# An attention front half rebuilt in float32: residual through the output projection, variance as a quadratic form, row-tiled keys and values

### What is the reference?

```python
h = emb_weight[o]                                   # o: hash of neighbouring ids; rows of 64
h = einsum('btd,md->btm', h, proj_weight) * scale   # 64 -> 256: the residual h
h = h + attn(layernorm(h), W_qk, W_v, W_out, b_out, conv)
h = h + ffn(layernorm(h), w_gate, w_up, w_down)
# attn: 8 heads, q and k of 64, v of 32
dots = einsum('bhid,bhjd->bhij', q, k) * 64 ** -0.5
attn = softmax(dots + bias)                         # bias: by clipped distance
out  = einsum('bhij,bhjd->bhid', attn, v) @ W_out + b_out
```

### What does the change do?

The front goes to float32 throughout, and the splits into halves disappear. Four things are different:

- The gathered rows are transposed as they are into `eT`, kept for four groups. The residual h is no longer computed ahead of attention: the output projection's accumulation in PSUM opens with `eT` times the projection `pt` (scale folded in), and the bias `b_out` is added with the result. GpSimd's bias addition and ScalarE's two copies of h per group go.
- The variance of h is e C e for a row e of the embedding, with a 64 x 64 matrix C from the fold: one small matmul per sequence, a product and a sum on VectorE in place of four statistics and four aggregations per group.
- Keys and values are products of 64 rows in float32, two at a time in the two halves of TensorE's rows, into two banks.
- The loop of groups is unrolled by four in place of two, and one reduction (`h_top`) moves to the next slot. The folds of `mv` and `pt` move from VectorE to ScalarE.

```diff
+            act.wait_ge(pe_fold, 3)
+            act.mul(c_unit[:, :], ps_m[:, 1, :], 1.0 / DM).then_inc(act_fold, 1)
+            act.wait_ge(act_fold, 3)
+            act.mul(c_unit[:, :], c_unit[:, :], a["scale"][:, 0:1]).then_inc(act_fold, 1)
+            act.wait_ge(act_fold, 4)
+            act.mul(a["c"][:, :], c_unit[0:ED, :], a["scale"][0:ED, 0:1]).then_inc(act_fold, 1)
+            act.wait_ge(pe_fold, 5)
+            act.copy(a["mv"][:, :], ps_w[:, 0, 0:DM]).then_inc(act_fold, 1)
+            act.mul(a["pt"][:, :], ps_w[0:ED, 1, 0:DM], a["scale"][0:ED, 0:1]).then_inc(act_fold, 1)
...
+                dve.tensor_scalar(a["g"][:, :, parity * ED:(parity + 1) * ED], ps, QK_SCALE, None, ALU.mult).then_inc(fold, 1)
...
-        V0, V1, NORMAL_SPLIT, NORMAL_WHOLE, RAW, H0, H1, Q0, Q1, Q2, Q3 = units = list(range(11))
+        V0, V1, NORMAL, RAW, K0, K1, K2, K3 = units = list(range(8))
...
+            for g in range(4):
                 for s in range(GS):
-                    slot(g, s, g % 2)
-            with eng.Fori(1, NG // 2 - 2) as pair:
-                for b in range(2):
+                    slot(g, s, g % 4)
+            with eng.Fori(1, NG // 4 - 1) as quad:
+                for b in range(4):
                     for s in range(GS):
-                        slot(pair * 2 + b, s, b)
+                        slot(quad * 4 + b, s, b)
...
-            def turn_raw(G):
-                pe.wait_ge(e_split, G * 2 + 2)
+            def turn_raw(G, par):
+                wait(pe, gathered[par], gathered_count(G, par))
                 unit_ready(G - 2, RAW)
+                pe.sem_inc(raw_wait, 1)
                 for s in range(GS):
-                    last = pe.transpose(ps_f[:, RAW % 2, 0:GT // 2].bitcast(F16)[:, s * P:(s + 1) * P], e_hl[:, s, :],
-                                        a["ident16"][:, :])
+                    last = pe.transpose(ps_f[0:ED, RAW % 2, s * P:(s + 1) * P], a["emb_rows"][:, par, s, :],
+                                        t["ident32"][:, :])
                 last.then_inc(front_done, 1)
-            def project_raw(G, k):
...
+            def quadratic(G, q4):
+                pe.wait_ge(front_read, before(G - 2, RAW) + 1)
                 for s in range(GS):
+                    last = pe.matmul(ps_f[:, 0, s * ED:(s + 1) * ED], eT[:, q4, s * P:(s + 1) * P], a["c"][:, :],
+                                     start=True, stop=True)
+                last.then_inc(z_done, 1)
+            def turn_normal(G):
+                pe.wait_ge(x_normed, G + 1)
+                unit_ready(G - 1, NORMAL)
                 for s in range(GS):
-                    last = pe.transpose(ps_f[:, NORMAL_WHOLE % 2, s * P:(s + 1) * P],
+                    last = pe.transpose(ps_f[:, NORMAL % 2, s * P:(s + 1) * P],
                                         x_dup[:, s, :, :].rearrange("p u d -> p (u d)"), t["ident32"][:, :])
                 last.then_inc(front_done, 1)
-            def keys(G, pair):
...
+            def keys(G, par, k):
+                wait(pe, front_read, before(G - 1, k))
+                if k == K0 and is_seq((G + 1) * GS):
+                    pe.wait_ge(z_times_e, G + 2)
+                for u in range(2):
+                    r = slice(u * ED, (u + 1) * ED)
+                    pe.matmul(ps_f[:, u, :], a["g"][r, k - K0 + u, :], xT[r, par, :], start=True,
+                              stop=True).then_inc(front_done, 1)
+            def values(G, par):
+                wait(pe, front_read, before(G, V0))
+                for s in range(GS):
+                    u = s % 2
+                    r = slice(u * ED, (u + 1) * ED)
+                    last = pe.matmul(ps_f[:, u, s // 2 * DM:(s // 2 + 1) * DM], xT[r, par, s * P:(s + 1) * P], a["mv"][r, :],
+                                     start=True, stop=True)
+                    if s > 1:
+                        last.then_inc(front_done, 1)
+            def front_units(g, s, par, q4):
                 nxt, raw = is_seq((g + 1) * GS), is_seq((g + 2) * GS)
                 if s == 0 and is_seq(g * GS):
-                    return [None, lambda: values(g, V0), lambda: values(g, V1)]
+                    return [None, lambda: values(g, par), None]
                 if s == 1 and nxt:
-                    return [lambda: turn_normal_split(g + 1), lambda: turn_normal_whole(g + 1),
-                            (lambda: turn_raw(g + 2)) if raw else None]
+                    return [lambda: turn_normal(g + 1), (lambda: turn_raw(g + 2, par)) if raw else None, None]
                 if s == 2 and nxt:
-                    return [(lambda: project_raw(g + 2, H0)) if raw else None,
-                            (lambda: project_raw(g + 2, H1)) if raw else None, lambda: keys(g + 1, 0)]
+                    return [(lambda: quadratic(g + 2, (q4 + 2) % 4)) if raw else None, lambda: keys(g + 1, 1 - par, K0), None]
                 if s == 3 and nxt:
-                    return [lambda: keys(g + 1, 1), lambda: keys(g + 1, 2), lambda: keys(g + 1, 3)]
+                    return [None, lambda: keys(g + 1, 1 - par, K2), None]
...
                 if is_seq(n - 2):
+                    wait(pe, h2_done, n - 2)
+                    e_cols = slice((s - 2) % GS * P, ((s - 2) % GS + 1) * P)
+                    pe.matmul(ps_y[:, 0:DM], eT[:, q4 if s > 1 else (q4 + 3) % 4, e_cols], a["pt"][:, :],
+                              start=True, stop=False)
                     pe.wait_ge(o_normed, n - 1)
-                    wait(pe, h2_done, n - 2)
                     for k in range(DT):
                         last = pe.matmul(ps_y[:, 0:DM], oT[:, s % 2, k * P:(k + 1) * P], a["wo"][:, k, :],
-                                         start=k == 0, stop=k == DT - 1)
+                                         start=False, stop=k == DT - 1)
                     last.then_inc(projected, 1)
...
-            def copy_raw(G):
+            def copy_raw(G, q4):
                 unit(G - 2, RAW)
-                act.copy(eT_hl[:, :], ps_f[:, RAW % 2, 0:GT // 2].bitcast(F16)).then_inc(front_read, 1)
...
+                wait(act, projected, (G - 3) * GS)
+                act.copy(eT[:, q4, :], ps_f[0:ED, RAW % 2, :]).then_inc(front_read, 1)
+            def copy_normal(G, par):
+                unit(G - 1, NORMAL)
                 wait(act, scores, (G - 1) * GS)
-                act.mul(xT[:, par, :], ps_f[:, NORMAL_WHOLE % 2, :], 1.0 / SC_X).then_inc(front_read, 1)
-            def copy_keys(G, par, pair):
-                k = Q0 + pair
+                act.copy(xT[:, par, :], ps_f[:, NORMAL % 2, :]).then_inc(front_read, 1)
+            def copy_keys(G, par, k):
                 unit(G - 1, k)
-                act.mul(kT[:, par, pair, :], ps_f[:, k % 2, :], 1.0 / (SC_X * SC_G)).then_inc(front_read, 1)
+                act.copy(kT[:, par, k - K0, :], ps_f[:, k % 2, :]).then_inc(front_read, 1)
             def copy_values(G, par, k):
                 if k == V0:
                     wait(act, mixed, (G - 1) * GS)
                 unit(G, k)
-                act.mul(v[:, par, 2 * k:2 * k + 2, :, :].rearrange("p s h d -> p (s h d)"), ps_f[:, k % 2, :],
-                        1.0 / (SC_X * SC_V)).then_inc(front_read, 1)
-            def front_units(g, s, par):
+                pairs_of_v = v[:, par, :, :, :].rearrange("p (a u) h d -> p a u (h d)", u=2)
+                act.copy(pairs_of_v[:, :, k, :], ps_f[:, k, :].rearrange("p (a f) -> p a f", f=DM)).then_inc(front_read, 1)
+            def front_units(g, s, par, q4):
                 nxt, raw = is_seq((g + 1) * GS), is_seq((g + 2) * GS)
                 if s == 0 and is_seq(g * GS):
                     return [None, lambda: copy_values(g, par, V0), lambda: copy_values(g, par, V1)]
                 if s == 1 and nxt:
-                    return [lambda: copy_normal_split(g + 1), lambda: copy_normal_whole(g + 1, 1 - par)] + (
-                        [lambda: copy_raw(g + 2)] if raw else [])
+                    return [lambda: copy_normal(g + 1, 1 - par)] + ([lambda: copy_raw(g + 2, (q4 + 2) % 4)] if raw else [])
                 if s == 2 and nxt:
-                    return ([lambda: copy_h(g + 2, H0), lambda: copy_h(g + 2, H1)] if raw else [None]) + [
-                        lambda: copy_keys(g + 1, 1 - par, 0)]
+                    return [None, lambda: copy_keys(g + 1, 1 - par, K0), lambda: copy_keys(g + 1, 1 - par, K1)]
                 if s == 3 and nxt:
-                    return [lambda: copy_keys(g + 1, 1 - par, 1), lambda: copy_keys(g + 1, 1 - par, 2),
-                            lambda: copy_keys(g + 1, 1 - par, 3)]
+                    return [None, lambda: copy_keys(g + 1, 1 - par, K2), lambda: copy_keys(g + 1, 1 - par, K3)]
                 return []
...
-            def add_bias(G):
...
-            def split_raw(G, par):
...
+            def multiply_z(G, par):
+                dve.wait_ge(z_done, G + 1)
+                wait(dve, var1_done, G)
```

(160 more changed lines are left out.)

105 lines of the change are left out of this document (22 added, 83 removed).

### Where does the old version spend its time?

One profiled execution on the slowest core, in us unless ns is written; L12 is line 12 of the kernel. 1 busy time (PEld: TensorE's weight loads), 2 busy tenths in 40 slices (PEclk: granted clock), 3 DMA queues, 4 the chain that ended last, 5 costly groups with the idle time before them and its releaser, 6 DMA issues.

```text
span 1040.7 us, 18380 instructions
## 1 busy us (share of the span) xinstructions
PE 867.2 (83%) x5732; PEld 510.9 (49%) x5732; DVE 837.9 (81%) x1282; ACT 722.9 (69%) x1579; POOL 201.8 (19%) x221
## 2 busy tenths in 40 slices
PE   4477777777777777773999999999979999499998
PEld 4344444444444444442344444444424444288887
DVE  4767888888888888875477768899988999978885
ACT  1368888888888888882233338888879999634332
POOL 4433333333333331100000002333310000000000
PEclk9989999999999999996899999999989999799999
DMA  7000000000000000000476778888856666747762
GB/s 231 9 6 26 26 27 25 25 25 25 25 25 25 25 26 22 21 21 27 139 256 218 249 251 281 265 283 278 286 170 191 195 200 199 278 160 238 248 216 76
DMA packets 62117, 138.43 MB, mean 133 GB/s; under 512 B 22208, under 2 KB 33792, under 8 KB 61952
## 3 DMA queue, kind: packets, MB, share of 16 engines
q1 hardware_dynamic: 59600, 135.64, 38.3%
q0 software_dynamic: 2048, 2.10, 1.0%
q10 hardware_dynamic: 432, 0.22, 0.1%
HBM read 65.59 MB, written 68.16 MB: 129 GB/s over the span
## 4 chain that ended last, share of the span: by engine, by line
PE 32%; DMA 7%; ACT 4%; DVE 4%; issue 3%; POOL 2%; SPq 1%; DVEq 0%; POOLq 0%; ACTq 0%
PE ps_c L1617 19%; PE ps_c L1263 12%; DMA work<-gate_scratch 6%; POOL work L1357 2%; ACT work L1316 1%; ACT work L1319 1%; DVE big L1395 1%; ACT wgate_hl L1322 1%; DMA work<-level_scratch 1%; SPq L1176 1%; DVE big L1420 0%; DVE xq_hl L1464 0%; DMA work<-work 0%; DMA level_scratch<-work 0%; DVE wgate_hl L1402 0%
## 5 line engine op out<-in xcount | busy, mean ns | idle before, releaser
L1617 PE MATMUL ps_c<-xq_hl,wup_hl 128*128 (+1 forms) x1152 | 255.4, 382 | 11.8 <-DVE amax L1390 6.0
L742 ACT ACTIVATE lg<-lg,row_max 128x128 f32<-128x128 f32 x512 | 197.4, 390 | 0.1
L1617 PEld LDWEIGHTS ps_c<-xq_hl,wup_hl 128*128 128x128 f16 x1152 | 111.6, 98 | 154.6 <-DVE amax L1390 11.9
L1263 PE MATMUL ps_c<-wdown_hl,work 128*128 128x256 f16 x1152 | 127.5, 274 | 7.5 <-DVE work L1471 7.5
L613 PE MATMUL ps_probs<-ident,lg 128*128 128x128 f32 x512 | 71.9, 285 | 73.2 <-ACT lg L742 73.1
L1617 PE MATMUL ps_c<-xq_hl,wgate_hl 128*128 (+1 forms) x576 | 127.0, 384 | 7.0 <-DVE xq_hl L1375 7.0
L1263 PEld LDWEIGHTS ps_c<-wdown_hl,work 128*128 128x128 f16 x1152 | 113.4, 98 | 21.6 <-issue 7.8
L1285 ACT COPY big<-ps_c 128x1536 f32<-128x1536 f32 x32 | 46.1, 1440 | 100.3 <-PE ps_c L1617 97.9
L1329 ACT CAST work<-xq_hl 128x1536 f16<-128x1536 int16 x32 | 47.1, 1472 | 81.8 <-DVE xq_hl L1464 81.8
L613 PEld LDWEIGHTS ps_probs<-ident,lg 128*128 128x128 f32 x512 | 56.4, 143 | 91.8 <-ACT lg L742 91.8
L742 ACT ACTIVATION_READ_ACCUMULATOR lg<-lg,row_max 128x1 f32 x512 | 97.3, 190 | 0.0
(11 more groups left out here) (189 smaller groups left out, 1472.8 us busy)
## 6 DMA issues: line engine op xcount, KB each, us to landing
gate_scratch<-big SPq DMA_DIRECT2D x32, 768.0 KB, 3.3
work<-gate_scratch SPq DMA_DIRECT2D x32, 768.0 KB, 4.5
level_scratch<-work SPq DMA_DIRECT2D x32, 384.0 KB, 2.5
work<-level_scratch SPq DMA_DIRECT2D x32, 384.0 KB, 3.4
qu_scratch<-work SPq DMA_DIRECT2D x32, 384.0 KB, 2.6
xq_hl<-qu_scratch SPq DMA_DIRECT2D x16, 768.0 KB, 5.6
h_scratch<-big SPq DMA_DIRECT2D x16, 512.0 KB, 2.6
xq_hl<-h_scratch SPq DMA_DIRECT2D x16, 512.0 KB, 6.4
```

Source lines behind the costliest of these rows:

```text
L742: last = act.activation(lg[:, b, q, :], lg[:, b, q, :], ACT.Exp, bias=row_max[:, b, q:q + 1], accum_out=sums[:, b, q:q + 1])
L1263: last = pe.matmul(ps_c[b % 2][:, s // 2, s % 2 * DM:(s % 2 + 1) * DM], o_hl[:, b % 2, xh, k * GT + s * P:k * GT + (s + 1) * P], t["wdown" ...
L1617: last = pe.matmul(ps[:, f, :], w[:, wh, k, cols], xq[:, xh, k, tok], start=i == 0, stop=i == len(terms) - 1)
```

### How fast was the old version?

| | us |
|---|---|
| time before, median of 3 (lowest to highest) | 1043.18 (1040.95 to 1043.3) |
| profiled execution, its own time | 1042.52 |
| its span | 1040.7 |

### Did it help?

New time over old: 0.9889, so faster.

The time fell from 1042.07 to 1029.3 us, medians of four runs each (1040.57 to 1043.3 before, 1028.73 to 1031.49 after): a ratio of 0.9889 with a 95% interval of 0.9871 to 0.9908. That is 12.8 us, where 22 were forecast; the time lies inside the forecast range of 1010 to 1033 us. The profiled execution took 1029.48 us with a span of 1027.3 us.

A forecast was written before the change was run, and what follows sets the result against it. ScalarE was taken to set the pace while attention runs with its front. From 1043 us, 18 us came off for attention and 4 for the start-up, giving 1021 us, with a range of 1010 to 1033.

The forecast's parts named there:

- ScalarE's copies are the path: Attention slots: ScalarE's copies out of PSUM set the pace; 11 a group before, three removed; VectorE stays behind ScalarE.
- The sum: Attention group: exposed copies cost 5.0 us before, seven of about 0.55 us (3.8 us) after; about 1.2 us less per group.
- TensorE's wait of 1.1 us per slot: Attention slots: TensorE's wait for the exponentials, 28.8 us in 26 slots, covers the added residual matmul of some 0.5 us.
- the front's own matmuls: TensorE in attention: the matmuls of the front were to get a little cheaper; no size given.
- the residual's matmul: TensorE, one per slot: half of an output projection of 4 x 380 ns, some 0.5 us in program order.
- the 18 that were forecast for attention: Attention groups: about 1.2 us less per group, 18 us over 15 groups.
- The start-up: Before the first slot: VectorE loses splits and statistics, estimated 3 to 5 us saved; 4 in the sum.
- the bias addition off the path: GpSimd's bias addition was taken as off the path, so no gain was counted for it.
- The feed-forward stage: The stage after attention: taken as untouched by the change, with nothing in the sum.
- The other side: Residual matmul and doubled keys delay scores: 64 slots grow some 0.2 us each, about 1056 us; slower by over 0.3%: 0.07.

### Why the prediction had the side right and the size too large

**What made the kernel faster.** The forecast was 22 us less, and 12.8 came. The attention groups became shorter, from 26.13 to 25.34 us, because ScalarE, which sets their pace, has less to do behind the copy of the probabilities. A copy that stands there is exposed: the next slot's exponentials start only after it. In the second slot of a group one exposed copy is left of two: 6.36 to 5.76 us. With three copies put back on ScalarE the second slot took 6.28 us, the second and third together 13.04 against 12.96 before the change, and the time 0.9969 of the kernel before in place of 0.9889. With eight small operations per group put back on VectorE, which kept it busy 72.80 us in place of 65.79 in a stretch of 84 (70.57 before the change), the slots did not move and the ratio was 0.99. So the argument that ScalarE's copies are the path and VectorE's work is not held.

**The first and the fourth slot** lost 0.2 us each, 6.59 to 6.39 and 6.58 to 6.39. Neither of these two runs changed that. The traces show what else differs: before, ScalarE waited for the second matmul of the values and of the keys (1.6 us in 14 copies and 1.3 us in 24 over 168 us); now the two matmuls, each in one half of TensorE's rows, are done before the copies start, and the two copies run back to back in 1.07 us. The second copy of the values before, and both after:

```profile
245.52 0.60 ACT L716 ACTIVATE v<-ps_front 128x512 f32<-128x512 f32 x1 [0.23 <-PE ps_front L566]
```

```profile
211.37 1.07 ACT L682 COPY v<-ps_front 128x512 f32<-128x512 f32 x2
```

No run took this alone, so it is the traces' reading. It also shows where the sum was lucky. The sum put 5.0 us per group on the copies before, of which eight were exposed, some 0.62 us each, and 3.8 us on seven after, some 0.55 each. The lower price makes about half of the forecast 1.2 us, and no reason was given for it. It came true in these two slots (6.39 us against 5.29 without front work: 1.10 us for two copies), by the shorter wait that the forecast did not name.

**The step that failed: that TensorE's wait of 1.1 us per slot covers what it has to do more.** The forecast was 1.2 us less per group; measured were 0.79. In the second, fourth and first slot it held. In the third, two exposed copies at 0.55 us would have made 6.39 us, 0.21 less than before, and the slot grew by 0.20. There the four small matmuls of the variance stand ahead of the transposes and take 1.10 us, where the half of h that stood there took 0.60; the prediction counted them among "the front's own matmuls", which were to get a little cheaper. In total they did (39.5 to 38.6 us of TensorE's time in 168 us), but the slot doesn't see the total. With the residual's matmul (0.59 to 0.70 us, taken as 0.5) and a second slot that had just become 0.6 us shorter, TensorE's slack, 1.32 us in that slot before, was used up: the transposes came without any wait for the exponentials, and ScalarE waited 1.35 us for them. With one of the four matmuls the slot took 6.39 us and the kernel 0.9826 of the time before. Thirteen groups have this slot; 0.41 us in each is 5.3 us of the 18 that were forecast for attention. No run took the residual's matmul out, so its share is read from the rows.

**The term that was left out: the loop.** The diff unrolls by four groups in place of two, and the sum had no price for it. At the one jump back the two slots around it took 3.65 us more than their neighbours, and the third 0.53: ScalarE stood for 1.73 us, TensorE waited 2.58 us for it and then ran at half its clock. Written out without a loop, the same slots took 6.39 and 6.44 us. The kernel before with nothing changed but a body of four groups got 5.0 us longer at the same place, and its ratio was 1.0066. In the three runs that changed something else and kept this loop, ScalarE stood for 1.64 to 1.77 us, and the two slots took 2.2 to 2.7 us more than their neighbours. The profile's instruction queues point at the cause: in the changed kernel one packet of 0.01 MB on such a queue started within ScalarE's stall, between 256.5 and 258.46 us, so did one in each of these three runs, and in the kernel before with the longer body two did, between 265.64 and 268. In the kernel before, whose loop of two groups jumps back four times between 156 and 372 us, these queues moved nothing in that time. Where the code runs straight on they move packets too, and ScalarE shows no such stall there. This fits the Trainium skill, "Runtime: NRT & Kernel Launch", section "Instruction fetch mechanics": "A taken branch whose target isn't in the current 2-page window forces a DMA fetch of the target page before execution can continue". The trace agrees as far as it goes: ScalarE waits for nothing recorded just there, only with the longer body, and instructions are moved meanwhile; that the packet was ScalarE's is not shown. The two terms account for the shortfall in attention: 18 less 5.3 and 4.2 is 8.5 us, and 8.3 were measured over the 63 slots.

**The start-up** was forecast at 3 to 5 us, and 4 went into the sum. The scores of the first sequence start at 54.96 us against 57.84, and the slots counted above 2.6 us earlier: the gain was there, a little under its range. One piece of it has another cause than the splits and statistics that were named. VectorE's normalisation took 2.81 us before, with GpSimd's bias addition of 2.33 us running beside it, and 0.69 us now that this is gone:

```profile
38.00 2.33 POOL L815 TENSOR_TENSOR big<-h_res,bout_row 128x1024 f32<-128x1024 f32 x1
38.07 2.81 DVE L886 TENSOR_TENSOR x_dup<-emb_rows,rs 128x512 f32<-128x512 f32 x1 [1.49 <-POOL rs L796]
```

```profile
33.81 0.69 DVE L818 TENSOR_TENSOR x_dup<-emb_rows,rs 128x512 f32<-128x512 f32 x1
```

The prediction had the bias addition off the path; here it stood beside work that the start waits for. How much of the 2.1 us reached the first slot no run shows.

**The feed-forward stage** was taken as unchanged. It has the same code in all kernels here, and took between 542.3 and 546.4 us in seven profiled executions, so the 1.7 us between the two that are compared are within that scatter, and nothing shows them to be an effect of the change.

**The other side.** That slots would grow by 0.2 us because TensorE's wait was needed came true in the third slot, though the matmuls of the variance made the difference and not only the named residual matmul; the other three slots became shorter by 0.60, 0.19 and 0.20 us.

### What carries over to other kernels?

Price a change slot by slot. A wait that covers a new piece of work on average doesn't cover it in the slot where that work stands ahead of the thing that others wait for; look at what each slot does between the last event of the engine that sets the pace and the next. When one engine's slots get shorter, the slack of the others shrinks with them. A longer loop body can bring a price of its own at the jump: look there for idle time without a releaser, for packets on the instruction queues, and for a lower clock of TensorE behind it.

### What did the runs show of the hardware?

- Four float32 matmuls of 64 columns (eight records) took 1.10 us and one took 0.43, while one float32 matmul of 256 columns took 0.59 to 0.70 us and four float16 records of 256 columns 0.60 us: with so few columns the number of matmuls counts for more than the columns. The weight loads of the small ones took 187 ns each, against 98 for float16. The Trainium skill, "TensorE: Matmul & The Clock Gate", section "Weight-path perf modes — Fast Weight Load (FWL) and DoubleRow", ties the fast load to 128 weights of a type other than float32; these rows agree.
- One jump back over four groups cost 3.65 us in two slots of the changed kernel (2.2 to 2.7 in its three variants that kept the loop) and 5.0 us in the old one; the jumps back over two groups cost nothing that shows in the slots (6.57 to 6.60 us). The spread goes with the clock behind the jump: 0.52 over 6 us in the changed kernel, 0.72 or 0.73 over as long in these variants.
- A VectorE product of two SBUF operands went from 0.69 to 2.81 us beside a GpSimd addition. The Trainium skill, "GPSIMD Engine Reference", section "1. Specifications", states that the two share SBUF interfaces, with contention where a VectorE instruction has two SBUF inputs; the rows agree, though no run took the addition away alone.
